# Moving value products and output products among the drain steps of an attention kernel

## What was changed

Value products 3 to 6 stand at steps 9, 13, 13, 15 and no longer at 11, 13, 15, 17. The first ten output products stand in the loop, two each at steps 13, 15, 17, 19 and 21, where six stood at 15, 17, 19, 19, 21, 21; the four others left the stretch behind the loop. The splits on ScalarE and VectorE follow in part: of value products 5 and 6 at steps 13 and 15 (were 14 and 18), and of output weights 8 and 9 at steps 14 and 15 (were 15 and 16). Value product 7 stays behind the loop with two output products ahead of it, where four stood.

```diff
-    VALUE_STEPS = (3, 5, 9, 11, 13, 15, 17)
+    VALUE_STEPS = (3, 5, 9, 9, 13, 13, 15)
     VALUE_BANK = (0, 1, 4, 5)
-    CONTEXT_STEPS = (5, 6, 7, 8, 12, 14, 18)
-    SPLIT_STEPS = (6, 7, 8, 9, 10, 11, 12, 13, 15, 16, 17, 19, 20, 21, 22, 23)
-    PRODUCT_STEPS = (15, 17, 19, 19, 21, 21)
+    CONTEXT_STEPS = (5, 6, 7, 8, 12, 13, 15)
+    SPLIT_STEPS = (6, 7, 8, 9, 10, 11, 12, 13, 14, 15, 17, 19, 20, 21, 22, 23)
+    PRODUCT_STEPS = (13, 13, 15, 15, 17, 17, 19, 19, 21, 21)
...
-                if last_turn(i) and s in VALUE_STEPS:
-                    value_product(VALUE_STEPS.index(s))
+                for n in range(len(VALUE_STEPS)):
+                    if last_turn(i) and s == VALUE_STEPS[n]:
+                        value_product(n)
...
             for h in range(len(PRODUCT_STEPS), XH):
-                if h == 10:
+                if h == 12:
                     value_product(XH // 2 - 1)
                 output_product(0, h)
```

## The computation

```python
scores = jnp.einsum('bhsr,bhlr->bhsl', q_r, k_r)
attn = jax.nn.softmax(scores, axis=-1)
ctx_c = jnp.einsum('bhsl,bld->bhsd', attn, kv_r)
ctx_lat = jnp.einsum('bhsd,hkd->bhsk', ctx_c, w_kc_kv)      # the value products
ctx = ctx_lat.transpose(0, 2, 1, 3).reshape(Bv, Sv, H * K)
return ctx @ Wo.T                                           # the output products
```

## The kernel as it stood

| | |
|---|---|
| median of three runs | 554.95 us |
| profiled execution: time, span | 555.15 us, 553.4 us |
| TensorE busy | 526.5 us (95%) |
| VectorE busy | 450.5 us (81%) |
| ScalarE busy | 364.7 us (66%) |
| share of TensorE in the chain that ended last | 78% |
| TensorE clock granted | 0.997 of full speed |

### Profiler output for the unedited kernel

How to read it: one execution, slowest core, us unless ns; L and a number is a source line. 1 busy time by engine, 2 the same in 40 slices (tenths; PEclk the granted TensorE clock), 3 DMA queues, 4 the chain that set the end, 5 groups by cost and what they waited for, 6 DMA issues and landing times.

```text
span 553.4 us, 10020 instructions
## 1 busy us (share of the span) xinstructions
PE 526.5 (95%) x3831; PEld 353.1 (64%) x3835; DVE 450.5 (81%) x650; ACT 364.7 (66%) x445; POOL 148.7 (27%) x202
## 2 busy tenths in 40 slices
PE   6989998799999999999999999999998899998996
PEld 3757763367666666767666676766677686454543
DVE  3354995999999999999999999999998833569686
ACT  2124535887887787788788688688688614995442
POOL 2367953002202202202202202202100001596500
PEclk9999999899999999999999999999999999999999
DMA  8999288999999999999999999999999987700001
GB/s 305 350 358 306 106 141 261 232 205 184 209 191 205 199 197 198 211 212 204 207 204 195 202 205 195 199 207 196 203 191 197 153 333 277 322 0 1 1 2 38
DMA packets 288350, 107.93 MB, mean 195 GB/s; under 512 B 276928, under 2 KB 278464, under 8 KB 286912
## 3 DMA queue, kind: packets, MB, share of 16 engines
q1 hardware_dynamic: 288320, 107.54, 89.6%
HBM read 37.79 MB, written 0.52 MB: 69 GB/s over the span
## 4 chain that ended last, share of the span: by engine, by line
PE 78%; DVE 10%; ACT 5%; DMA 4%; issue 2%; SPq 1%; ACTq 0%; DVEq 0%
PE ps L679 19%; PE ps L681 9%; PE ps L661 9%; PE ps L662 9%; PE ps L663 9%; PE ps L711 4%; PE ps L722 3%; DMA keys<-ctxT 2%; DVE rows L1300 2%; PE ps L788 2%; PE ps L733 2%; DVE split L1272 2%; PE ps L629 1%; PE ps L631 1%; PE ps L630 1%
## 5 line engine op out<-in xcount | busy, mean ns | idle before, releaser
L679 PE MATMUL ps<-pT,VH 128*128 128x256 f16 x1024 | 195.7, 273 | 3.7 <-DMA pT<-split 3.7
L681 PE MATMUL ps<-pT,VL 128*128 128x128 f16 x1024 | 182.6, 219 | 0.0
L1300 DVE TENSOR_SCALAR_CACHE_REDUCE rows<-ps,qback 128x1024 f32<-128x1024 f32 x128 | 163.6, 1280 | 17.8 <-PE ps L663 17.4
L1052 ACT ACTIVATE split<-rows,rz 128x2048 f16<-128x2048 f32 x64 | 124.6, 1995 | 67.7 <-DVE rz L1240 67.6
L1272 DVE SCALAR_TENSOR_TENSOR split<-rows,rz,split 128x2048 f16<-128x2048 f32 x64 | 150.1, 2348 | 2.9 <-ACT split L1052 2.1
L679 PEld LDWEIGHTS ps<-pT,VH 128*128 128x128 f16 x1024 | 100.4, 98 | 44.0 <-DMA pT<-split 5.7
L1038 ACT ACTIVATE rows<-rows,negm 128x2048 f32<-128x2048 f32 x64 | 127.2, 1988 | 0.2 <-DVE negm L1305 0.2
L681 PEld LDWEIGHTS ps<-pT,VL 128*128 128x128 f16 x1024 | 100.4, 98 | 27.3 <-issue 0.4
L542 POOL TENSOR_TENSOR ctx_c<-acc 128x128 f32<-128x128 f32 x32 | 23.9, 748 | 296.5 <-ACT acc L1027 296.5
L661 PE MATMUL ps<-KH,qcur 128*128 128x512 f16 x256 | 97.5, 381 | 3.3 <-DVE rows L1300 3.3
L662 PE MATMUL ps<-KL,qcur 128*128 128x512 f16 x256 | 97.5, 381 | 0.0
(11 more groups left out here) (187 smaller groups left out, 622.7 us busy)
## 6 DMA issues: line engine op xcount, KB each, us to landing
w_sb<-w SPq DMA_DIRECT2D x3, 2816.0 KB, 15.6
wq_sb<-wq SPq DMA_DIRECT2D x4, 1024.0 KB, 8.1
wo_sb<-wo SPq DMA_DIRECT2D x16, 256.0 KB, 5.3
wkcq_sb<-wkcq SPq DMA_DIRECT2D x4, 768.0 KB, 9.7
keys<-ctxT SPq DMA_DIRECT2D x8, 256.0 KB, 8.6
stage<-ctxT SPq DMA_DIRECT2D x16, 128.0 KB, 9.0
stage<-kcos SPq DMA_DIRECT2D x8, 256.0 KB, 9.1
stage<-ksin SPq DMA_DIRECT2D x8, 256.0 KB, 9.6
```

The costliest lines, as they stand in the source:

```text
L679: nc.tensor.matmul(bank(6 + r % 2, 0, 256), VH[:, 4 * b + k, :], p.rearrange("p x q -> p (x q)"), start=(b == 0 and k == 0), stop=False)
L681: last = nc.tensor.matmul(bank(6 + r % 2, 0, 128), VL[:, 4 * b + k, :], p[:, 0, :], start=False, stop=(b == 7 and k == 3))
L1052: nc.scalar.activation(split[:, split_slot(r, half), :, 0, :], rows[:, k, half * 2048:(half + 1) * 2048].rearrange("p (b k) -> p b k", k=1 ...
L1300: nc.vector.tensor_scalar(rows[:, k, c * 1024:(c + 1) * 1024], ps[:, score_bank(s) * 512:(score_bank(s) + 2) * 512], qback[:, r // 2:r // ...
```

## On the chip

About level: a run takes 0.34% less time than it did.

Over 22 runs of each on the same chips the changed kernel took 553.43 us (median) and the kernel before 555.16 us. The ratio of the two is 0.9966, 95% interval 0.9953 to 0.9979, which is 1.9 us less (1.2 to 2.6). The profiled spans, 551.2 and 553.4 us, differ by 2.2 us, but 0.25 us of that lies ahead of the change: VectorE's sum of row 31 (the last row) starts at 419.00 us before and at 418.75 us after. The program is the same in both up to there, but the granted clock was not. Each gives the length, the busy time of TensorE's matmuls, of its weight loads, of VectorE, ScalarE and GpSimd, and behind them the granted clock, the DMA share and GB/s. The clock was 0.98 of full speed before and 1.00 after; that this makes the 0.25 us is not shown.

What follows compares the result with a forecast made beforehand. TensorE, stopped by the transposing DMA until 431.26 us and never after until the output products end, bounds the last turn. 0.92 + 2 x 0.70 = 2.3 us, less 0.1 and 0.05, gains about 2.1 us: 552.8 us, range 552.2 to 553.9.

Steps and rivals of the forecast that it cites:

- The gain is the work taken from behind step 14 to ahead of it: Last turn, TensorE: one value product (0.92 us) and two output products (0.70 us each) go ahead of 431.26 us, 2.3 us gained.
- Step 13 would be over-full: Step 13: two value and two output products, 3.25 us, where 2.9 us lie; 0.1 us taken off, at worst 0.3.
- The splits of value product 7 would be covered by two output products: Behind the loop: the splits end about 1.4 us behind value product 7, about what two products cover; 0.05 us lost.
- The loop ends 0.3 to 0.6 us later: Loop end: the next weights start so much later, but are first read after the output products.
- The wait before step 14 is the DMA's own: Before step 14: TensorE idles 1.86 us, stopped by the transposing DMA of row 30's quarters.

## Afterwards

### Why the prediction was right, and which term was off

The main cause of the 1.9 us: one value product and two output products more now stand ahead of step 14, where TensorE, which bounds this stretch, used to wait for quarters from the transposing DMA. It waited 3.65 us in all before the change (0.35, 1.44 and 1.86 us, before steps 8, 10 and 14), and 1.39 us after it (0.35, 0.52, 0.52, before steps 8, 10 and 12). 0.36 us was given back behind the loop. 3.65 - 1.39 - 0.36 = 1.90 us, and the output products end 1.91 us sooner, counted from the mark, the start of VectorE's sum of the last row (419.00 us before, 418.75 us after).

- *The gain is the work taken from behind step 14 to ahead of it, one value product (0.92 us) and two output products (1.40 us).* Held for this change, in the traces. With the value products moved alone the output products ended 0.83 us sooner; with the output products moved alone 1.62 us; with only the two output products at step 13 beside the value products, and the other moves of the change undone, 2.38 us, against 1.91 us for the whole change. What the change shuffles behind step 14 brings nothing.
- *Step 13 would be over-full and cost 0.1 to 0.3 us.* The cost was nothing that can be seen: step 12 began 7.72 us after the mark instead of 8.00, and step 14 at 12.23 instead of 12.26.
- *The splits of value product 7 would be covered by two output products but for 0.05 us.* This is the term that was mis-sized: it cost 0.36 us. The split ended at 448.10 us where the products ended at 448.13, so the ends were compared rightly; what was left out is that after the wait the signal took until 448.25 and the first matmul behind it held the chain for 0.47 us and not 0.23, for its weight load began only at 448.22, where weight loads in this stretch otherwise begin 0.22 us ahead of their matmul and beside the one before it (447.51 for 447.73). The sum should have read 2.3 - 0.36 = 1.9 us. The same gap of 0.11 to 0.12 us and the same 0.47 us stand in the two other traces with two output products ahead of value product 7, and in none with four.
- *The loop ends 0.3 to 0.6 us later, and that costs nothing.* Held: the next weight loads are issued 25.73 us after the mark instead of 25.25, and the stretch behind the output products is as long as before (90.0 us).
- *The wait before step 14 is the DMA's own, set apart from what TensorE does.* The prediction took this for granted, and it is not so in general. When value products 3 and 4 were moved the other way, behind step 14, nothing was lost in the trace (0.16 us gained; the timed ratio of 1.0007, 0.9979 to 1.0036, does not exclude a loss of 1.8 us), since the quarter of step 14 came 1.8 us sooner. In the kernel before, a 16 KB packet of an instruction queue started 10.3 us after the mark, the DMA engines then moved next to nothing for 1.3 us, and the quarter landed at 12.2. In the eight traces the quarter landed at 12.2 and 12.3 us where the packet started at 10.3 and 10.4, and at 10.4 to 10.7 in the six where it started at 10.7 or later, the changed kernel (10.49) among them. So it is in part luck that step 14 starts at the same time before and after (12.26 and 12.23 us): before, the late quarter set it, and after, TensorE's own work at step 13. TensorE had finished step 13 of the kernel before at 10.4 us, so without the packet the wait there would by estimate have been 0 to 0.3 us and not 1.86. When six dummy matmuls were taken from the program's start in the kernel before, the packet moved to 15.0 us, the wait before step 14 fell to 0.27 us and one of 0.95 us before step 18 took its place, so that 0.46 us was gained in the trace and not 1.8: there the pause held up another quarter while TensorE was close behind the DMA. In the changed kernel TensorE has a backlog of value and output products at these steps, and no quarter from step 14 on is late in its trace.

The Trainium skill, "Runtime: NRT & Kernel Launch", section "Instruction fetch mechanics", says that an engine's code is refilled in 16 KiB blocks over a DMA queue of its own, and that the cost of crossing such a block is "mostly hidden". The size agrees with the 0.02 MB packet here; that the cost is hidden does not fit this drain, where the quarter came 1.5 to 1.9 us later in the two traces with the packet ahead of its landing than in the six others.

What stays open is what sets the packet's time, and whether the packet makes the pause. The code is most likely TensorE's. In the kernel before, over the first eleven packets of this queue (32 to 210 us), TensorE started 197 to 287 instructions from one packet to the next, 249 on average, against 19 to 38 of VectorE and 13 to 38 of ScalarE. That taking twelve instructions out at the start moved the packet from 10.3 to 15.0 us is not shown: when it started, TensorE had started between 6516 and 6589 instructions in the eight traces, a spread of six times those twelve, and twelve more at the start of the changed kernel moved nothing (10.9 us both times). For the packet as the maker of the pause speaks how often the two stand together. From 130 us of the span to the last quarter the eight traces have 64 such packets, eight in each. All 64 were followed within 0.7 us by 1.0 to 1.8 us with under 15 GB/s (in the kernel before, the last three packets at 210.4, 413.7 and 429.3 us, their pauses from 210.8, 414.3 and 429.7). One other pause is as long; a few of 0.6 to 0.8 us have no such packet near (at 291.6 and 354.4 us in the kernel before). Still, nothing was run without the packet. No kernel was profiled several times, so how far its packet wanders is not known.

### What to carry to other kernels

Where the bounding engine waits for a paced DMA, fill each wait with independent work up to the wait's length, and leave the rest of that work where it covers other latencies: moving four more output products forward opened a gap behind the loop that cost 0.36 us in the trace. When two ends are compared to see whether a latency is covered, add the signal and the first matmul's uncovered weight load, 0.36 us in this kernel, unless the cover is longer by a clear margin. A wait read from one profile need not be a constant of the kernel: before counting on it, see whether an instruction packet or a DMA pause lies inside it.

### What the hardware showed that was not expected

A single packet of an instruction queue (16 KB: 18 of them are 0.29 MB on the profile's page) was followed by 1.3 to 1.7 us in which the core's DMA engines moved at most about 12 GB/s, where they moved 130 to 390 around it; all 64 such packets between 130 us and the last transpose, in eight traces, were followed by a pause of at least 1.0 us. The pause lay 10.7 to 12.0 us after the start of the last row's sum in the kernel before and 15.6 to 17.3 us after it with six dummy matmuls fewer at the program's start, and began 0.4 and 0.6 us after the packet's start. A gap of 0.12 us in TensorE's work behind the loop cost 0.36 us, since the next matmul held the chain for 0.47 us instead of 0.23.
